# Adaptive-LayerNorm block with a two-way selective scan: where TensorE spreads B for the next even unit

**Profiler page.** One profiled execution on the slowest core, in us unless ns is written; L12 is line 12 of the kernel. 1 busy time (PEld: TensorE's weight loads), 2 busy tenths in 40 slices (PEclk: granted clock), 3 DMA queues, 4 the chain that ended last, 5 costly groups with the idle time before them and its releaser, 6 DMA issues.

```text
span 12875.9 us, 179717 instructions
## 1 busy us (share of the span) xinstructions
PE 10136.8 (79%) x51484; PEld 5770.6 (45%) x51484; DVE 11970.8 (93%) x7080; ACT 10828.8 (84%) x23460; POOL 11412.2 (89%) x5924
## 2 busy tenths in 40 slices
PE   5667877878787887877878778787878878778777
PEld 2334544444444454544444444454444445444445
DVE  5999999999999999999999999999999999999992
ACT  5788888888888898888888888888888988888883
POOL 4889999999999999999998999999999999999992
PEclk7788989999898998989989898998989989899898
DMA  2223333333333333333333333333333333333332
GB/s 86 81 84 112 122 109 124 123 107 113 113 126 114 114 126 102 128 112 120 121 110 117 110 126 122 107 120 106 126 114 116 122 109 125 110 121 119 109 110 97
DMA packets 610267, 1459.04 MB, mean 113 GB/s; under 512 B 68929, under 2 KB 110033, under 8 KB 604673
## 3 DMA queue, kind: packets, MB, share of 16 engines
q1 hardware_dynamic: 609152, 1446.18, 34.0%
HBM read 1355.09 MB, written 90.83 MB: 112 GB/s over the span
## 4 chain that ended last, share of the span: by engine, by line
PE 28%; issue 25%; DVE 18%; ACT 15%; POOL 11%; DMA 1%; DVEq 0%; POOLq 0%; SPq 0%; ACTq 0%
DVE state L1267 11%; PE driven L882 10%; POOL state L1297 9%; PE y_ps L904 6%; ACT state L1078 5%; ACT v_sb L1091 5%; DVE driven L1256 4%; PE q_ps L837 4%; PE q_ps L824 2%; PE b_ps L872 1%; PE p_ps L745 1%; POOL v_sb L1364 1%; DVE dt_sb L1240 1%; PE p_ps L769 1%; PE p_ps L760 1%
## 5 line engine op out<-in xcount | busy, mean ns | idle before, releaser
L1297 POOL TENSOR_TENSOR state<-state,c_rep 128x1024 f32<-128x1024 f32 x4096 | 9736.7, 2402 | 1049.6 <-DVE state L1267 1047.3
L1267 DVE TENSOR_TENSOR_SCAN state<-state,driven 128x1024 f32<-128x1024 f32 x4096 | 9107.2, 2270 | 430.9 <-PE driven L882 375.5
L1078 ACT ACTIVATE state<-ud_rep,cols_sb 128x512 f32<-128x512 f32 x8192 | 5211.5, 710 | 2.4 <-DMA ud_rep<-ud_rows 0.2
L1091 ACT ACTIVATE v_sb<-u_t,b_t 128x128 f32<-128x128 f32 x12288 | 4064.2, 504 | 1352.0 <-PE driven L882 1348.2
L882 PE MATMUL driven<-consts_sb,v_sb 128*128 128x128 f32 x16384 | 2625.6, 313 | 1675.6 <-DVE state L1267 1639.4
L882 PEld LDWEIGHTS driven<-consts_sb,v_sb 128*128 128x128 f32 x16384 | 2120.2, 161 | 3307.1 <-DVE state L1267 2173.8
L904 PE MATMUL y_ps<-state,consts_sb 128*32 128x512 f32 x16384 | 2458.5, 676 | 415.3 <-POOL state L1297 412.3
L1256 DVE TENSOR_TENSOR driven<-ud_rep,b_ps 128x1024 f32<-128x1024 f32 x2048 | 2391.3, 1213 | 18.0 <-DMA ud_rep<-ud_rows 18.0
L837 PE MATMUL q_ps<-hid,wq_sb 128*128 128x256 f32 x7936 | 2034.9, 401 | 140.2 <-ACT hid L1056 67.5
L837 PEld LDWEIGHTS q_ps<-hid,wq_sb 128*128 128x128 f32 x7936 | 1468.6, 195 | 843.8 <-issue 656.7
L1364 POOL TENSOR_TENSOR v_sb<-u_t,b_t 128x512 f32<-128x512 f32 x1024 | 1117.4, 1091 | 13.0 <-ACT u_t L1004 13.0
(11 more groups left out here) (141 smaller groups left out, 5530.0 us busy)
## 6 DMA issues: line engine op xcount, KB each, us to landing
c_rep<-bc_rows SPq DMA_DIRECT2D x2048, 256.0 KB, 3.0
ud_rep<-ud_rows SPq DMA_DIRECT2D x512, 512.0 KB, 4.0
wq_sb<-in_h SPq DMA_DIRECT2D x512, 512.0 KB, 3.8
wq_sb<-in_f SPq DMA_DIRECT2D x128, 512.0 KB, 4.1
wp_sb<-in_win SPq DMA_DIRECT2D x64, 512.0 KB, 4.1
dt_sb<-conv_taps SPq DMA_DIRECT2D x32, 1024.0 KB, 5.3
ud_rows<-u_pad SPq DMA_DIRECT2D x128, 256.0 KB, 3.4
ud_rows<-dt_sb SPq DMA_DIRECT2D x128, 256.0 KB, 3.6
```

Source lines behind the costliest of these rows:

```text
L1078: ins = act.activation(state[:, unit % STATE_RING, j, :], ud_rep[:, nth % 2, j, 1, :], ACT.Exp, scale=a_neg[:, d, c, j, g:g + 1])
L1091: ins = act.activation(v_sb[:, unit // 2 % V_RING, tt, :, :, n].rearrange("p j e -> p (j e)"), u_t[:, nth % 2, tt, :], ACT.Identity, scale ...
L1267: dve.tensor_tensor_scan(flat, flat, driven[:, q % DRIVE_RING].rearrange("p j t -> p (j t)"), 0.0, ALU.mult, ALU.add).then_inc(scanned, 1)
L1297: pool.tensor_tensor(part, part, c_rep[:, unit % ROW_RING, :].unsqueeze(1).to_broadcast([P, 2, T]), ALU.mult).then_inc(was_read, 1)
```

**Timings so far.**

| what | before |
|---|---|
| median of 3 runs | 12897.9 us |
| the profiled execution | 12877.73 us, span 12875.9 us |
| VectorE (DVE) busy | 11970.8 us, 93% |
| GpSimd (POOL) busy | 11412.2 us, 89% |
| ScalarE (ACT) busy | 10828.8 us, 84% |
| TensorE (PE) busy | 10136.8 us, 79% |
| VectorE, L1256 (drives of even units) | 2391.3 us, 2048 times |
| TensorE, L872 (spread of B) | 519.1 us, 1024 times, 507 ns each |
| idle of TensorE before transposes L882, until a scan ends | 1639.4 us, 726 times |
| idle of TensorE before sums L904, until GpSimd's product ends | 412.3 us, 286 times |
| idle of ScalarE before `v_sb` L1091, until transposes end | 1348.2 us, 540 times |
| granted TensorE clock, mean of the execution | 0.903 |
| granted TensorE clock, 6000 to 6050 us | 0.93 |
| granted TensorE clock, 6450 to 6500 us | 0.76 |

**Computes.**

```python
xz = x @ W_in.T
xp, z = jnp.split(xz, 2, axis=-1)
xc = _silu(causal_depthwise_conv(xp) + conv_b)
x_dbl = xc @ W_xp.T
dt_lo, Bm, Cm = (x_dbl[..., :R], x_dbl[..., R:R + N], x_dbl[..., R + N:])
dt = jax.nn.softplus(dt_lo @ W_dt.T + dt_b)
def step(h, inp):
    xt, dtt, Bt, Ct = inp
    dA = jnp.exp(dtt[:, :, None] * A)
    h = dA * h + (dtt * xt)[:, :, None] * Bt[:, None, :]
    y = jnp.einsum('ben,bn->be', h, Ct)
    return (h, y)
y = (scan(step) + xc * Dp) * _silu(z)
return y @ W_out.T
```

**Change tried.** In TensorE's stream, in an even unit, the matmul that spreads B for the next even unit is issued before the transposes of half 1 of the odd unit and not after them. It follows the sum of the unit before (in the first unit of a pass, the transposes of half 0). No instruction is added or removed.

```diff
                     if to_drive:
-                        drive(at, unit + 1, 1)
                         if unit + 2 < UNITS:
                             spread(at, unit + 2)
                         elif at.has("next"):
                             spread(at, unit + 2)
+                        drive(at, unit + 1, 1)
                     side(at, unit)
```

**Estimate beforehand.** VectorE was taken to bound the kernel. Added waits of 4.5, 2.7 and about 1.5 us made 8.7 us an entry, 140 us over 16 entries, less some 20 us: 13018 us, range 12935 to 13110 us.

**Effect.** The edit cost 1.5% of the run time.

The changed kernel takes 13089.24 us (median of 4 runs, 13073.96 to 13110.07) against 12898.3 us of the kernel before on the same chip: a ratio of 1.015, 95% interval 1.0138 to 1.0162. It is slower by about 191 us.

What follows compares the result with a forecast made beforehand.

Steps and rivals of the forecast that it cites:

- the first: Fourth scans of unit pairs, per batch entry: 5 waits of about 1.4 us grow by 0.9 us each, 4.5 us.
- the two others: Per entry: 9 smaller fourth-scan waits x 0.5 us, about 60% staying, 2.7 us; new waits where slack was under 0.5 us, 1.5 us.
- the gain set against them: Side work gets back some 20 us over 16 entries because the spread now fills TensorE's wait.
- VectorE bounds it: VectorE is busy 93% of the span; its largest idle time before scans, 375.5 us, ends with the transposes for odd units.
- the spread's reader gains nothing from having it early: The spread's reader, VectorE's next drive, comes two scans later, so an early spread gains nothing.
- the move is free in an easy unit: Half-1 transposes end 1.1 us before the scan needing them starts; the spread eats 0.4 us of that slack.
- a wait at the low clock grows by 0.8 to 1.0 us: Where TensorE is late, at granted clock 0.76, a fourth scan already waiting 1.35 us waits 0.8 to 1.0 us more.
- The size of the terms: Per batch entry, 4.5, 2.7 and about 1.5 us of added waits make 8.7 us, or 140 us over 16 entries.
- every place keeps its clock: Implicit in the sum: the 5 waits of about 1.4 us and 9 smaller ones, counted before the change, set the cost after it.
- the smaller waits often stood behind a sum that waited for GpSimd: The 9 smaller fourth-scan waits per 800 us, mostly 0.3 to 0.6 us, were often behind a sum that waited for GpSimd.
- all entries are alike: Waits counted in one stretch of 800 us, about one batch entry, give 8.7 us, taken for all 16 entries as 140 us.
- The strongest way to the other side: Side work starting 0.5 us earlier halves half-0 transposes' waits, giving about 12835 us; chance of over 0.2% faster 0.06.

**Why the prediction was right.**

The main cause of the measured loss of 191 us: VectorE, which bounds the kernel, waits longer before the last of the four scans of each pair of units, because the spread now stands in an unbroken TensorE chain (half-0 transposes, sum, spread, half-1 transposes) that this scan waits for. Idle time before those fourth scans rose from 193 to 451 us, 212 of the 258 us in pairs whose sum starts at the low TensorE clock (1.2 GHz). In such a pair the chain grew by 0.70 us on average, from 5.03 to 5.73 us, and the wait by 0.66 us. With the spread moved out of that chain, ahead of half 0, the kernel took 12934 us; with the spread left ahead of half 1 but the sum taken out of the chain, it took 12819 us, less than the 12886 us of the kernel before beside it. With the old order and an extra, unused spread put in front of the half-1 transposes it took 13182 us.

The time fell in the predicted range, but the forecast was 120 us of loss and 191 us came. The mechanism held: a longer TensorE chain goes into VectorE's wait where the clock is low. Of the terms of the sum the first was too large and the two others too small, and the gain set against them was too small as well, so that errors cancelled in part; that the total came within the range owes something to this luck.

Point by point:

- That VectorE bounds it and that the spread's reader gains nothing from having it early: right. The scans' own time stayed at 2270 to 2272 ns, and the idle time before them grew by 230.7 us, against 232 us between the two profiled spans. The match is closer than the account deserves: idle time before VectorE's other work fell by 36 us, and its instructions took 27 us more.
- That the move is free in an easy unit, where TensorE is at full clock with 1.1 us to spare: mostly right. In 580 pairs whose sum starts at full clock, fourth scans wait 53 us in all, against 9 us before. The 44 us are not nothing, but only 0.08 us a pair.
- That a wait at the low clock grows by 0.8 to 1.0 us: somewhat too much. One such wait, followed at the same place in an entry, grew from 1.35 to 2.04 us, by 0.69 us. The chain of pairs wholly at the low clock grew from 5.73 to 6.45 us, by 0.72 us.
- The size of the terms: too small, 8.7 us an entry before the gain, against 14.2 us measured in the 14 middle entries. Averaged over these by the place of the pair in its entry, the 4 places with waits over 1 us added 1.4 us (predicted 4.5), the 10 with 0.25 to 1 us added 7.7 us (predicted 2.7), and the 50 with less added 5.1 us (predicted 1.5). Two of the 4 grew by 0.76 and 0.88 us, but two shrank a little, since TensorE was back at full clock earlier in their chain. The terms that came out too small are the other two. The 10 places with smaller waits grew by 0.77 us each, more than the 0.5 us of which 60% was to stay, the price of the spread at full clock. Among the 50, half of the 5.1 us came from three places whose chains ran at the full clock for a good part before (0.79 to 1.0 on average) and less so after (0.63 to 0.71); the last pair of the entry went from no wait to 1.08 us.
- That every place keeps its clock, which the sum took for granted: wrong. 262 pairs had their sum start at the low clock in both kernels, and they make 168 of the 258 us. Another 54 came to the low clock and added 59 us, 48 left it and gave 13 us back, and all others added 43 us.
- That the smaller waits often stood behind a sum that waited for GpSimd: wrong. Of 193 us before fourth scans in the kernel before, only 7 us followed a sum that had started over 0.25 us after half 0's end. They were low-clock waits too: 221 of the 236 waits over 0.25 us were in pairs whose sum starts at the low clock.
- That all entries are alike: wrong. The first grew by 41 of the 232 us between the spans, and the middle ones by 12.4 us each. The first one has the most low-clock time, 312 us of 780 before and 396 us of 821 after.
- The 20 us that the side work gets back: too small. Waits before third scans fell by 32 us, and VectorE's idle time before its other work by 36 us. The strongest way to the other side, waits before half-0 transposes halved and a faster kernel, rested on this gain being larger than the loss; the 68 us are about a quarter of it. The prediction read such waits as 8.6 us in 800 us of the trace, which is too low: they are 11.5 us, one of 2.65 us among them.

The clock itself as the cause was the strongest rival, since the low-clock time rose from 2505 to 3071 us. The runs speak against it: with the sum behind half 1 it was 2798 us and the kernel was faster than before; with half of the spread ahead it was 2269 us, less than before, and the kernel was slower by 0.44%. And the number of pairs whose sum starts at the low clock hardly moved, 310 to 316. Of the 0.70 us by which their chain grew, 0.62 us is the spread's place between the sum and the half-1 transposes, and only 0.08 us are slower transposes and sums. With the extra spread it was 5.74 us, with the spread ahead of half 0 it was 5.01 us.

The clock does set the price of the chain, though: the spread takes 0.79 us at the low and 0.50 us at the full clock, and where transposes and sum run at full clock the scans mostly cover the chain anyway. The pairs that lay wholly at the low clock from half 0 to half 1 rose from 34 to 70, and their fourth scans wait 2.04 us on average against 0.83 us. Pairs that changed their clock level between the kernels make a net 46 of the 258 us. How the order of the matmuls moves the low-clock stretches against the pairs wasn't isolated and stays open.

**What to carry to other kernels.**

Moving an instruction within one in-order engine is not free because it is short: look at which other engine waits for what now stands behind it, and whether the engine arrives there with time to spare. Judge the spare time at the lowest clock that the trace shows on that stretch, since here 0.7 us more in a chain that was already a little longer than the scans beside it was paid some 300 times. Put work whose reader is far away where the engine waits anyway or behind the last thing that is waited for; here taking the sum out of the chain gained 0.5% even with the spread in it. Look then at what the moved work made late in turn: of the 119 us won before the scans only 55 us reached the span.

**What the runs showed of the hardware.**

- After idle stretches of 5.5 to 6.7 us TensorE ran 8 transposes in 1.97 us and the sum in 1.94 us, at a granted clock of 0.50, against 1.09 and 1.07 us at full clock, although the engine was busy for 78% to 82% of the span in all these kernels.
- The spread of 512 columns took 0.79 us at the low and 0.50 us at the full clock, and each half of 256 columns 0.38 us at the full one. Cut in two it took 0.76 us at full clock, half as much again.
- The time at the low clock lay between 2269 and 3071 us in six kernels that differ only in the place, the cut or the number of one short matmul and in the place of the sum, and it didn't follow the execution time: 2269 us in a kernel of 12935 us, 2798 us in one of 12819 us.
